# Two powers on GpSimd placed ahead of two indirect DMAs at the end of an attention and routed-FFN layer

**Trace summary.** How to read it: one execution, slowest core, us unless ns; L and a number is a source line. 1 busy time by engine, 2 the same in 40 slices (tenths; PEclk the granted TensorE clock), 3 DMA queues, 4 the chain that set the end, 5 groups by cost and what they waited for, 6 DMA issues and landing times.

```text
span 287.9 us, 6205 instructions
## 1 busy us (share of the span) xinstructions
PE 274.8 (95%) x1886; PEld 248.9 (86%) x1886; DVE 222.1 (77%) x700; ACT 206.7 (72%) x569; POOL 155.8 (54%) x215
## 2 busy tenths in 40 slices
PE   7998999999999999999999999999999999997990
PEld 4787999999999999999999999998999999887890
DVE  3688777777777777777888788999878977688771
ACT  3588777777787777777777777877777777851540
POOL 3647644444433346555556756656588482275543
PEclk9999999999999999999999999999999999999996
DMA  6493111111101111111111111111111200200331
GB/s 186 126 288 94 42 39 36 36 36 30 34 32 34 37 39 34 38 36 41 36 36 39 36 40 36 38 39 36 40 56 62 70 19 2 71 5 0 104 118 36
DMA packets 18842, 15.53 MB, mean 54 GB/s; under 512 B 1641, under 2 KB 18178, under 8 KB 18818
## 3 DMA queue, kind: packets, MB, share of 16 engines
q1 hardware_dynamic: 18242, 13.65, 16.5%
q0 software_dynamic: 576, 1.58, 1.6%
HBM read 12.60 MB, written 2.63 MB: 53 GB/s over the span
## 4 chain that ended last, share of the span: by engine, by line
PE 84%; DVE 6%; ACT 3%; POOL 3%; issue 2%; SPq 1%; DMA 1%; POOLq 0%; DVEq 0%; ACTq 0%
PE bank L388 18%; PE bank L390 17%; PE bank L389 17%; PE bank L489 8%; PE ps_out L388 6%; PE ps_out L390 6%; PE ps_out L389 5%; PE bank L542 2%; PE bank L467 2%; POOL hid_lo L1326 2%; ACT hid L776 1%; DMA bias_rows<-in_L_ffn_b 1%; DVE beats L1069 1%; POOL rstd L1285 1%; DVE hid_lo L1149 0%
## 5 line engine op out<-in xcount | busy, mean ns | idle before, releaser
L715 ACT ACTIVATE probs<-probs,negmax 128x512 f32<-128x512 f32 (+3 forms) x128 | 72.6, 575 | 6.9 <-DVE negmax L861 5.5
L1202 POOL TENSOR_TENSOR wd_hi<-wd_raw,zero 128x256 fp32r<-128x256 f32 x32 | 24.6, 770 | 91.8 <-DVE probs L922 86.8
L722 ACT CAST pT_hi<-bank 128x512 fp32r<-128x512 f32 (+2 forms) x96 | 43.5, 488 | 29.3 <-PE bank L489 28.3
L861 DVE CUSTOM_DVE_ANT_0 probs<-bank,mask_row 128x512 f32<-128x512 f32 (+3 forms) x128 | 59.2, 483 | 0.6 <-PE bank L390 0.6
L868 DVE TENSOR_TENSOR pT_lo<-bank,pT_hi 128x512 fp32r<-128x512 f32 (+2 forms) x96 | 53.0, 553 | 6.9 <-ACT pT_hi L722 6.3
L489 PEld LDWEIGHTS bank<-ident_r,prob_words 128*128 128x128 f32 x320 | 34.0, 140 | 5.5 <-issue 0.2
L388 PE MATMUL bank<-kT_hi,qT_hi 128*128 128x512 f32 (+2 forms) x96 | 37.3, 389 | 0.2 <-DVE qT_lo L815 0.2
L388 PE MATMUL ps_out<-wp_hi,yT_hi 128*128 128x256 f32 x124 | 37.2, 300 | 0.0
L390 PE MATMUL ps_out<-wp_hi,yT_lo 128*128 128x256 f32 x124 | 35.0, 283 | 0.0
L389 PE MATMUL ps_out<-wp_lo,yT_hi 128*128 128x256 f32 x124 | 34.9, 282 | 0.0
L489 PE MATMUL bank<-ident_r,prob_words 128*128 128x128 f32 x320 | 34.8, 240 | 0.0
(11 more groups left out here) (164 smaller groups left out, 729.4 us busy)
## 6 DMA issues: line engine op xcount, KB each, us to landing
wd_raw<-in_L_attn_W_d SPq DMA_DIRECT2D x32, 128.0 KB, 2.2
wp_raw<-in_L_attn_W_proj SPq DMA_DIRECT2D x32, 128.0 KB, 2.0
wf_raw<-in_L_ffn_w SPq DMA_DIRECT2D x2, 1024.0 KB, 7.4
x_nat<-in_L_attn_x SPq DMA_DIRECT2D x4, 256.0 KB, 3.0
out<-z_all SPq DMA_DIRECT2D x4, 256.0 KB, 2.3
picked<-ranked SPq DMA_DIRECT2D x2, 258.0 KB, 2.8
wlat_raw<-in_L_attn_W_lat SPq DMA_DIRECT2D x1, 128.0 KB, 3.3
bproj_all<-in_L_attn_b_proj SPq DMA_DIRECT2D x1, 128.0 KB, 3.4
```

Of the source, the lines that this page charges most:

```text
L715: act.activation(p_tile(s, j), p_tile(s, j), ACT.Exp, bias=negmax[:, s, j:j + 1], scale=-1.0, accum_out=sums[:, s, j:j + 1]).then_inc(exp_ ...
L722: act.copy(pT_hi[:, turns[n][3]], turns[n][2]).then_inc(pt_hi_done, 1)
L861: dve.tensor_tensor_reduce(p_tile(s, j), score_bank[j], mask_row[:, (TILES - 1 - j) * P:], -SCALE, -MASKED, ALU.add, ALU.min, accum_out=ne ...
L1202: pool.tensor_tensor(hi, src, nothing, ALU.add).then_inc(hi_done, 1)
```

**Timings so far.**

| what | us |
|---|---|
| measured, median of 3 runs | 289.24 (289.1 to 289.38) |
| the profiled execution's own time | 289.59 |
| its span in the trace | 287.9 |
| TensorE busy | 274.8 |
| VectorE busy | 222.1 |
| ScalarE busy | 206.7 |
| GpSimd busy | 155.8 |

**Task.**

```python
# x: (2, 512, 256)
k = x @ W_lat + b_lat                                   # (2, 512, 128), keys and values
q = (x @ W_d + b_d)                                     # 16 heads of 128
y = softmax(causal(q k^T / sqrt(128))) k                # per head
x = layernorm(x + y @ W_proj + b_proj)
scores = x @ router_weight + router_bias
top, indices = top_k(scores, 256)                       # per batch
h = gelu(x[indices] @ w1 + b1)
out = x; out[indices] += (h @ w2 + b2) * sigmoid(top)
return layernorm(out)
```

**Modification.** The last loop of GpSimd's program becomes two: first the two powers, each behind its own wait for the variance, and then the two indirect DMAs. No instruction is added or taken away, and nothing changes on another engine.

```diff
             for r in range(RCH):
                 pool.wait_ge(last_var_done, r + 1)
                 pool.tensor_tensor(rstd[:, 2 * BATCH + 1, r:r + 1], ve[:, 2 * BATCH + 1, r:r + 1],
                                    minus_half[:, r:r + 1], ALU.pow).then_inc(rstd_done[1], 1)
+            for r in range(RCH):
                 put_back(1, r)
```

**After the run.** The kernel needs nearly the same time, 0.15% less.

The changed kernel takes 288.98 us (median of 22 runs, 288.53 to 289.28) against 289.29 us (median of 22 runs) for the kernel before in the same rounds: 0.31 us less by the medians. The ratio is 0.9985, with a 95% interval of 0.9978 to 0.9992, so the gain is real and lies between 0.23 and 0.64 us. The profiled execution has a span of 287.3 us, against 287.9 us; the profiled execution of the kernel before took 289.59 us, 0.30 us more than its median, and that of the changed kernel 288.99 us, about its median. So the spans overstate the gain.

What follows compares the result with a forecast made beforehand. Bound: GpSimd's two DMAs back to back behind the second power. Power ends near 282.8, 0.30 us gap, first DMA 283.1 to 284.15, 0.30 us gap, second ends 285.41 to 285.49; launch 289.05 us, range 288.75 to 289.55.

Steps and rivals of the forecast that it cites:

- The bound before: End of kernel: second tile's power, VectorE's normalization and second indirect DMA form one serial chain, last DMA ending at 285.65 us.
- The bound after: GpSimd's end: both indirect DMAs back to back behind the second power, the last ending at 285.41 to 285.49 us.
- The size: End of the last indirect DMA on GpSimd: 0.16 to 0.24 us gained against 285.65 us.
- The feared case: GpSimd's first DMA needs full 0.79 us start-up after the power, each DMA 1.07 us or more; kernel 289.6 us, 0.12% slower.
- goes: Last DMA on GpSimd: the 0.79 us of waking up after the wait disappears, but the first DMA's 1.04 us joins the path.

**Why the prediction was right, and which of its terms were off.**

**The main cause.** The second power no longer waits on GpSimd for the first tile's indirect DMA, whose 1.04 us had held it up. It starts 0.56 us earlier after its variance (0.23 in place of 0.79 us). With that alone, the first DMA left out altogether, the stretch from the second variance to the end of the last DMA went from 3.65 to 3.07 us, 0.58 us less. The first DMA then has to run between the second power and the last DMA, and gives 0.21 us of it back; most of its 1.04 us runs beside the normalization and the last DMA's start-up. What remains is 3.28 us, 0.37 us less than before, beside 0.31 us less in the measured time.

**The bound before: right.** The prediction had the second tile's power on GpSimd, its normalization on VectorE and the last DMA on GpSimd as one serial chain. A VectorE instruction that made the normalization 0.21 us later in the kernel before made that stretch 0.20 us longer (289.33 us against 289.16 us).

**The bound after: right.** The prediction had the two DMAs back to back on GpSimd as the new bound, and the normalization no longer in it. The same extra VectorE instruction in the changed kernel moved the stretch by 0.01 us, and a third power on GpSimd, which delays no normalization, moved it by 0.52 us, its whole step. The margin is small: the DMA could have begun 283.07 + 0.79 = 283.86 us by the normalization, and began at 284.09 us, so 0.23 us are left. (In this one trace the normalization's record is 0.47 us long; in the seven others it is 0.41 us, which would leave 0.29 us.)

**The size: low.** The local gain was put at 0.16 to 0.24 us; the trace has 0.37 us. The mis-sized term is the gap between the second power and the first DMA. The prediction borrowed 0.30 us from the gap between two DMAs; it measured 0.18 us, and 0.18 to 0.19 us in three kernels with other VectorE or GpSimd work added. The last DMA took 0.96 us, the lower end of the 0.96 to 1.04 us allowed. With that length the prediction's gain is 0.24 us, and the gap's 0.12 us account for all but 0.01 us of what is missing to 0.37 us. In the launch, 0.19 us of gain were forecast and 0.31 us measured, and 0.19 us lies just below the interval of 0.23 to 0.64 us. The predicted 289.05 us is only 0.07 us above the measured 288.98 us, and part of that nearness is luck: the kernel before measured 289.24 us in the three runs that the forecast started from and 289.29 us in 22.

**The feared case: did not come.** An indirect DMA's start-up is the time from the end of the instruction that satisfies its wait to the beginning of its own record; it was 0.79 us in the kernel before. The feared case wanted all of it between the second power and the first DMA. 0.18 us passed there. The first tile had been normalized since 280.70 us, and GpSimd's sequencer had passed the wait for it by 281.99 us, as the second power began. The DMA's record began 0.75 us after that, at 282.74 us, so the start-up was not saved: all of it but the last 0.18 us ran beside the power. With a third power on GpSimd, which held the engine until the start-up was over, the gap after the power was 0.19 us. So in the changed kernel the start-up and the power held the first DMA about equally: by the 0.73 us that the kernel before shows from the passed wait to the record it could begin at 282.72 us, and by the 0.19 us after the power's end (282.56 us) at 282.75 us.

**A phrase that was too strong.** The prediction said that the 0.79 us after the wait "goes". It is not removed. With the normalization put 0.62 us later in the changed kernel, the last DMA began 0.77 us after the normalization, and the gap between the two DMAs grew to 0.59 us. In the changed kernel the start-up merely runs while GpSimd is still in the first DMA. The last DMA starts at the later of two moments: 0.30 us after the DMA ahead of it, or 0.77 to 0.79 us after its wait is satisfied.

The Trainium skill, page "DMA: Bandwidth & Descriptors", section "Anatomy of one DMA — SWDGE (gpsimd) path", says that any wait on a semaphore is handled by the issuing sequencer before dispatch, not by the DMA engines. The traces agree: the wait shows on GpSimd's sequencer, ahead of the DMA's own record, and the records of batch 1's two DMAs stay 0.96 to 1.06 us long however late the wait ends. The same section puts the sequencer's dispatch at about 50 ns. Here 0.50 us pass from the end of the wait to the sequencer's next record; if that is the dispatch, it takes ten times as long for this indirect DMA, and the measurement decides.

**What stays open.** The 0.79 us of start-up divide, in the kernel before, into 0.06 us until the sequencer has passed the wait, 0.50 us until its next record and 0.23 us until the DMA's record. What is done in the last two was not taken apart. The difference of the two spans is 0.6 us, of which 0.23 us lie ahead of the second variance. The six other traces have that variance between 281.47 and 281.81 us, and the kernel before with the normalization made later, which has the old order on GpSimd, has it earliest of all. So I put the 0.23 us down to scatter; no run was made for it.

**What to carry to other kernels.**

When a short instruction that others wait for stands in an engine's queue behind a long one whose result only the end needs, move it ahead, but price both new chains: the one that gets shorter (here by 0.58 us) and the queue in which the long one now stands later (which gave back 0.21 us). Take a gap from rows of the same sort, power to DMA and not DMA to DMA. Count an indirect DMA's start-up from the moment the sequencer has passed its wait: it runs beside whatever the engine is still doing, and it is paid in full only where the engine has nothing else to do. For an effect of a tenth of a per cent, compare a local stretch of the traces and not the spans, which here differed by up to 0.5 us ahead of the edited part.

**What the runs showed of the hardware.**

- An indirect DMA of 128 rows on GpSimd began 0.77 to 0.79 us after the instruction that satisfied its wait had ended, for batch 1's tiles in every kernel where it waited for it; 0.30 us after another indirect DMA, and 0.18 to 0.19 us after a power of 128x1.
- That start-up runs while the engine is busy with the instruction ahead. With the changed order the sequencer had passed the last DMA's wait and gone on to its next record by 283.62 us, 0.16 us before the first DMA's record ended.
- The label "issue" can hide a late engine. With the normalization ending 0.18 us before the first DMA did, the profile put the whole 0.59 us gap down to issue, though the gap without the delay is 0.30 us.
- VectorE's independent 128x256 multiply added 0.21 us to what followed it, while its record is 0.29 us long: the records of neighbouring instructions overlap, so what one more costs is the distance between starts.
